# Gathering the first expert chunk from a second table, with the last tokens' rows put in by one-hot products

## The chip, the cores and the metric

The kernel runs on one core of a Trainium2 chip. The metric is the device time of one execution, in microseconds, as the median of several runs.

## The reference

A transformer block in float32 on 2 sequences of 1024 tokens with 128 features (N = 2048 tokens). First attention with 16 heads of 8 features, a relative bias added after the softmax, layer norm, residual and another layer norm. Then a mixture of experts with a fixed chunk size, and a last residual and layer norm:

```python
logits = xf @ Wr.T                                   # 8 experts
topk_vals, topk_idx = jax.lax.top_k(logits, 2)
w = softmax(topk_vals)
idx_flat = topk_idx.reshape(-1); w_flat = w.reshape(-1)
sort_idx = jnp.argsort(idx_flat)                     # 4096 rows, by expert
rev = sort_idx // 2
perm = xf[rev]
chunks = perm.reshape(8, 512, 128)                   # cut every 512 rows
h = gelu(einsum('ecd,edf->ecf', chunks, W1))         # erf form
eo = einsum('ecf,efd->ecd', h, W2).reshape(4096, 128)
out = zeros.at[rev].add(eo * w_flat[sort_idx][:, None])
```

The rows are sorted by expert and then cut into eight chunks of exactly 512, so chunk 0 holds the first 512 rows in sorted order. It goes through W1[0] and W2[0], wherever the border between experts 0 and 1 lies. Which rows stand in a chunk is known only once the counts of all experts are, that is, after the last token is routed.

## The kernel before

**Attention.** The tokens are worked on in five passes (`ITS`): three of four tiles of 128 tokens (`it` 0 to 2), two of two tiles (`it` 3 and 4; `it` 4 is `LAST`, with `LAST_TILES` = 2). A pass has four units, one for four heads each. ScalarE takes the exponentials of all scores (L645); TensorE makes scores (L768) and the products with the values (L779), and does the layer norm's and router's small products for the pass before in between.

**A pass's tail.** For each pass VectorE centres (`center`), asks GpSimd for the inverse roots (L556; GpSimd waits on `var_ready`, twice a pass), normalises, routes (`choose`) and ranks (`take_ranks`). The result for each token and each of its two experts k is a row `pay[k]` (128 features, a destination, a weight) and an index `row_idx` = expert * NR + rank. GpSimd copies the features to `pay[1]` (L569) and, when `rows_ready` comes, sends each tile of 128 rows with an indirect DMA into the table `by_rank` in device memory (L578): eight sends for a pass of four tiles, four for one of two. For pass `it` all this happens while the units of pass `it` + 1 run, and for the last pass after attention has ended. GpSimd works strictly in the order in which its instructions are written: inverse roots, copy and sends of one pass, then those of the next.

**From ranks to chunks.** In `by_rank` every expert has its own region of NR rows, filled with zeros ahead of time by one large DMA (L544). A gather (L594) reads, for each of 128 partitions, four consecutive rows from `slot_row` on, and so 512 rows for one chunk. When a group of four crosses the border between two experts, its rest must be the first rows of the next expert. So up to three rows ("heads") of each expert are copied behind the end of the expert before ("tails"): SP loads the heads that are there before the last pass (`heads_old`, L449), TensorE adds those of the last pass with one-hot products (L1009), ScalarE copies (L693), TensorE selects with `head_sel` (L1014), ScalarE copies again (L695), and GpSimd sends these 21 rows to `tail_to` (L586). VectorE computes `head_sel`, `tail_to` and `slot_row` from the counts (L1422 to L1446, in this order). GpSimd then waits for all sends and issues the eight gathers, chunk 0 to 7.

**The chunks.** `turn_rows` transposes a chunk (L979), VectorE copies it (L1451; half of chunk 0 is copied by ScalarE, L701), `first_product` multiplies by W1 into four PSUM banks (L992), ScalarE applies GELU to each (L705), `second_products` multiplies by W2 (L997), VectorE weighs (L1454) and GpSimd scatters rows into `by_slot` (L600). TensorE's order, written out by hand: turn 0, half of first product 0, turn 1, the other half, and then for c = 0 to 5: first product c+1, turn c+2, second products c. While TensorE waits for the gather it runs `keep_clock_up(n)`: n matmuls (L725) whose result nobody reads.

At the start GpSimd makes the constants (`step(...)`, 26 of them, the last one L523) and then issues three of the transfers of K's parts (L382, for `k_low_loaded`), which the first scores wait for.

Of the kernel before, what the change touches and what calls it, by code (L numbers as in the profile page):

```python
# [66 lines left out]
SAFE = 36.0  # L67
CONST_STEPS = 26

# [30 lines left out]
def build(nc, x_rows, x_t, w_qkv_t, bias_toeplitz, bias_last, gamma, beta, wr_t, w1, w2, out):  # L100
    ctx = ExitStack()
    with ctx:
# [10 lines left out]
        by_rank = nc.dram_tensor("by_rank", (NE * NR, ROWF), F32, kind="Internal").ap()  # L113
        by_slot = nc.dram_tensor("by_slot", (2 * N, E), F32, kind="Internal").ap()

# [82 lines left out]
        head_ok = sb("head_ok", [P, 1])  # L198
        head_sel = sb("head_sel", [P, NP])
        tail_rows = sb("tail_rows", [NP, ROWF])  # L200
        shift2 = sb("shift2", [P, ST])
# [15 lines left out]
        xg_t = [xt_sb[:, i * CHUNK:(i + 1) * CHUNK] for i in range(2)]  # L217
        y_g = [xt_sb[:, (2 + i) * CHUNK:(3 + i) * CHUNK].rearrange("p (t d) -> p t d", d=E) for i in range(2)]
        spare = probs[:, 2 * FC:, :].rearrange("p r n -> p (r n)")
        xg = [xg_first[c][:] if c < OWN_ROWS else  # L220
# [13 lines left out]
        aux_loaded = [sem(f"aux_loaded{i}") for i in range(6)]  # L234
        rank_zeroed = sem("rank_zeroed")
        maxima_zeroed = sem("maxima_zeroed")
        q_cleared = sem("q_cleared")
# [237 lines left out]
        def _(pool):  # L475
# [31 lines left out]
            for k in range(2):  # L507
# [47 lines left out]
            def inverse_roots(n):  # L555
                nc.gpsimd.tensor_tensor(rstd[:, 0:n], var_eps[:, 0:n], expo[:, 0:n], ALU.pow).then_inc(rstd_ready, 1)  # L556

            for it, (_, first, nt) in enumerate(ITS):
                for k in range(2):
# [16 lines left out]
                for k in range(2):  # L576
                    for t in range(first, first + nt):
                        pool.indirect_dma_start(out=by_rank, in_=pay[k][:, t, :], in_offset=None,  # L578
                                                out_offset=bass.IndirectOffsetOnAxis(ap=row_idx[:, k, t:t + 1], axis=0)
                                                ).then_inc(rows_sent, 16)  # L580

# [6 lines left out]
                                    ).then_inc(tails_sent, 16)  # L588
            pool.wait_ge(slots_known, 1)
            pool.wait_ge(rows_sent, 2 * NT * 16)  # L590
            pool.wait_ge(tails_sent, 16)

            for c in range(NE):
# [24 lines left out]
        def _(act):  # L618
# [73 lines left out]
            act.wait_ge(heads_ready, 1)  # L692
            nc.scalar.copy(heads[:], SLOTS[5][0:NH, 0:ROWF]).then_inc(heads_copied, 1)  # L693
            act.wait_ge(tails_ready, 1)
            nc.scalar.copy(tail_rows[:], SLOTS[4][0:NP, 0:ROWF]).then_inc(tails_copied, 1)  # L695

            act.wait_ge(const_step, CONST_STEPS)
            nc.scalar.activation(act_spare[:], ones[:, 0:1], ACT.Gelu)

# [20 lines left out]
        def _(pe):  # L720
# [253 lines left out]
            def turn_rows(c):  # L974
                pe.wait_ge(gathered[c], 16)
                for t in range(BLOCK):

                    at = 1 if c == 0 and t < BLOCK // 2 else c % 2
                    last = nc.tensor.transpose(bank[:, at, t * P:(t + 1) * P], xg[c][:, t, 0:E], ident[:])  # L979
                    if c == 0 and t == BLOCK // 2 - 1:  # L980
                        last.then_inc(half_turned, 1)
                last.then_inc(xg_turned, 1)
# [36 lines left out]
            keep_clock_up(6)  # L1019
            pe.wait_ge(tails_sent, 16)  # L1020
            keep_clock_up(12)
            turn_rows(0)
            keep_clock_up(2)
            first_product(0, range(FC // 2))
            turn_rows(1)
            first_product(0, range(FC // 2, FC))

            def second_products(c):
# [4 lines left out]
                if c >= HALVED:  # L1033

                    pe.wait_ge(xg_copied, c + 2)
                for t in range(BLOCK):
                    last = second_product(c, result_slot(c, t), t)
                    if t == BLOCK - 1 or piece(c, t + 1) > piece(c, t):
                        last.then_inc(chunk_done, 1)


            for c in range(NE - 2):
                first_product(c + 1, range(FC))
                turn_rows(c + 2)
                second_products(c)
# [39 lines left out]
        def _(dve):  # L1085
# [253 lines left out]
            for u in range(UNITS):  # L1339
# [13 lines left out]
                if u == 8:  # L1353
                    dve.wait_ge(bias_ready, 4)
                if u == 7:
                    take_base(1, 0)
# [38 lines left out]
                if u in SPLITS:  # L1395
# [3 lines left out]
                    for i in range(2):  # L1399
# [24 lines left out]
            own(nc.vector.tensor_tensor_scan(ends[:], counts[:], iota8[:, 0, :], 0.0, ALU.add, ALU.bypass))  # L1424

            nc.vector.tensor_tensor(tail_pos[:].rearrange("p (e j) -> p e j", j=TAIL), tail_j[:],
                                    ends[:, 0:NE - 1].unsqueeze(2).broadcast_to([P, NE - 1, TAIL]), ALU.add)
# [9 lines left out]
            nc.vector.tensor_copy(tail_to[:], tail_sum[:]).then_inc(tails_known, 1)  # L1437

            own(nc.vector.tensor_scalar(skips[:], counts[:], -1.0, float(NR), ALU.mult, ALU.add))
            own(nc.vector.tensor_tensor(slot_add[:], slot_j[:].unsqueeze(1).broadcast_to([P, NE - 1, NE]),  # L1440
                                        ends[:, 0:NE - 1].unsqueeze(2).broadcast_to([P, NE - 1, NE]), ALU.is_ge))
            own(nc.vector.tensor_tensor(slot_add[:], slot_add[:],
                                        skips[:, 0:NE - 1].unsqueeze(2).broadcast_to([P, NE - 1, NE]), ALU.mult))
            own(nc.vector.tensor_reduce(slot_sum[:], slot_add[:].rearrange("p e j -> p j e"), AX_X, ALU.add))
            own(nc.vector.tensor_tensor(slot_f[:], slot_sum[:], slot_j[:], ALU.add))
            nc.vector.tensor_copy(slot_row[:], slot_f[:]).then_inc(slots_known, 1)  # L1446

# [11 lines left out]
            for c in range(NE):  # L1459
                if c + 2 < NE:  # L1460
                    copy_rows(c + 2)
                nc.vector.tensor_copy(meta_to[:, c].unsqueeze(2), xg[c][:, :, TO:TO + 1])
                if c >= 2:
# [61 lines left out]
```

## Time and profile before

| | us |
|---|---|
| median of 3 runs | 366.98 (366.65 to 367.78) |
| profiled execution | 368.07 |
| its span | 366.1 |
| TensorE busy | 333.6 (91%) |
| ScalarE busy | 272.1 (74%) |
| VectorE busy | 134.7 (37%) |
| GpSimd busy | 110.3 (30%) |

The span is the time from the first to the last instruction; the execution's time has 1.97 us around it. Busy shares are averages over stages with different limits, so they don't say what bounds a stage; the chain that ended last and the timelines do. A timeline row gives the start, the duration (of a group: from its first start to its last end), the engine, the line and the tiles, and in brackets the engine's idle time before it with what ended it; "issue" is idle time that no wait of the profile explains.

### The profile page before, as it was taken

What the parts mean: (1) busy time and instruction counts of PE and PEld (TensorE: products, weight loads), DVE (VectorE), ACT (ScalarE), POOL (GpSimd) and SP (SyncE); (2) the same over time, 40 slices, a digit from 0 to 9 for tenths busy, and PEclk for the clock granted to TensorE, in tenths of its full rate; (3) what the DMA queues carried; (4) which work ended last, traced back from release to release, by engine and by line L of the source; (5) the groups of instructions that cost most, each with busy time, mean ns of one, the idle gap of its engine ahead of it and who ended that gap; (6) DMA issues with size and microseconds to landing.
All of it is one profiled execution on the core that took longest, in us unless ns stands there. A gap on an engine that the chain in (4) does not pass through costs nothing.

```text
span 366.1 us, 6776 instructions
## 1 busy us (share of the span) xinstructions
PE 333.6 (91%) x2750; PEld 133.5 (36%) x2753; DVE 134.7 (37%) x507; ACT 272.1 (74%) x328; POOL 110.3 (30%) x133
## 2 busy tenths in 40 slices
PE   7789999999999999999999999999378999999770
PEld 4322222222222222122222344343124667779430
DVE  4761116447734223513110742433650122322052
ACT  2699999999999999999999999999121333222014
POOL 9300260001500340200070205404256145557422
PEclk9999999999999999999999999999959999999997
DMA  4858529920270013300010000000004333222253
GB/s 137 214 164 229 131 101 377 386 99 2 59 191 18 23 38 109 99 0 3 0 53 9 2 2 31 31 3 24 9 30 138 126 112 126 94 95 87 60 205 115
DMA packets 21340, 34.14 MB, mean 93 GB/s; under 512 B 2685, under 2 KB 15100, under 8 KB 21180
## 3 DMA queue, kind: packets, MB, share of 16 engines
q1 hardware_dynamic: 15548, 16.24, 15.3%
q0 software_dynamic: 5328, 16.73, 13.5%
q10 hardware_dynamic: 432, 0.72, 0.6%
q8 instruction: 22, 0.36, 0.4%
q14 instruction: 10, 0.08, 0.1%
HBM read 13.12 MB, written 14.27 MB: 75 GB/s over the span
## 4 chain that ended last, share of the span: by engine, by line
ACT 50%; PE 34%; DMA 6%; DVE 4%; issue 2%; POOL 2%; SPq 1%; ACTq 0%; DVEq 0%; POOLq 0%
ACT probs L645 49%; PE bank L779 8%; PE s L997 7%; PE s L992 7%; PE s L768 5%; SPq L382 1%; DVE stats L1245 1%; DMA q_all<-part 1%; DMA wqkv_sb<-in_w_qkv_t 1%; DMA v_aug<-by_slot 1%; PE bank L810 1%; POOL by_rank L578 1%; PE bank L979 1%; PE bank L997 1%; DMA xg<-by_rank,slot_row 1%
## 5 line engine op out<-in xcount | busy, mean ns | idle before, releaser
L645 ACT ACTIVATE probs<-s 128x1024 f32<-128x1024 f32 x256 | 236.2, 1168 | 2.6 <-PE s L768 1.7
L779 PE MATMUL bank<-probs,v_aug 128*16 128x512 f32 (+1 forms) x1280 | 134.8, 511 | 0.6 <-ACT probs L645 0.3
L578 POOL DMA_INDIRECT by_rank<-pay,row_idx x32 | 31.2, 976 | 82.2 <-DVE pay L1337 74.0
L768 PE MATMUL s<-q_all,toep 64*128 64x256 bf16 (+1 forms) x384 | 45.9, 311 | 2.7 <-ACT probs L645 0.2
L768 PE MATMUL s<-q_all,k_all 64*128 64x512 bf16 x256 | 40.8, 382 | 3.3 <-DMA q_all<-part 1.0
L779 PEld LDWEIGHTS bank<-probs,v_aug 128*16 128x16 f32 x1280 | 24.4, 95 | 47.3 <-issue 40.4
L600 POOL DMA_INDIRECT by_slot<-xt_sb,meta_to x32 | 30.7, 960 | 27.7 <-DVE xt_sb L1454 20.3
L705 ACT ACTIVATE probs<-s 128x512 f32<-128x512 f32 x28 | 16.7, 597 | 29.1 <-PE s L992 29.1
L556 POOL TENSOR_TENSOR rstd<-var_eps,expo 128x4 f32<-128x4 f32 (+1 forms) x10 | 9.0, 899 | 81.8 <-DVE var_eps L1251 81.8
L768 PEld LDWEIGHTS s<-q_all,toep 64*128 64x128 bf16 x384 | 13.2, 94 | 47.6 <-ACT probs L645 37.8
L997 PE MATMUL s<-w_g,probs 128*128 128x128 f32 x224 | 26.3, 275 | 0.0
L997 PEld LDWEIGHTS s<-w_g,probs 128*128 128x128 f32 x224 | 25.7, 192 | 0.1
L992 PE MATMUL s<-xt_sb,w_g 128*128 128x512 f32 x56 | 25.3, 594 | 0.2 <-DVE xt_sb L1451 0.2
L768 PEld LDWEIGHTS s<-q_all,k_all 64*128 64x128 bf16 x256 | 8.9, 93 | 41.0 <-ACT probs L645 34.3
L1230 DVE RECIPROCAL rden<-bank 128x16 f32<-128x16 f32 (+1 forms) x20 | 4.8, 238 | 48.0 <-PE bank L797 48.0
L714 ACT ACTIVATE pay<-s,shift,rstd 128x128 f32<-128x128 f32 x14 | 5.2, 459 | 18.5 <-DVE shift L1484 18.3
L1224 DVE COPY out_t<-bank 128x512 f32<-128x512 f32 (+1 forms) x20 | 11.6, 581 | 19.0 <-PE bank L779 18.6
L1451 DVE COPY xt_sb<-bank 128x512 f32<-128x512 f32 (+1 forms) x8 | 5.3, 658 | 29.9 <-PE bank L979 29.9
L992 PEld LDWEIGHTS s<-xt_sb,w_g 128*128 128x128 f32 x56 | 10.1, 190 | 10.7 <-issue 10.0
L725 PE MATMUL s<-q_all,ones_bf 128*128 128x512 bf16 x32 | 9.7, 446 | 3.4 <-DVE var_eps L1251 2.2
L797 PE MATMUL bank<-ident,out_t 128*128 128x128 f32 x64 | 11.4, 290 | 0.6 <-DVE out_t L1224 0.6
L797 PEld LDWEIGHTS bank<-ident,out_t 128*128 128x128 f32 x64 | 6.6, 140 | 12.2 <-issue 10.2
(206 smaller groups left out, 296.0 us busy)
## 6 DMA issues: line engine op xcount, KB each, us to landing
by_rank<-xg POOLq DMA_DIRECT2D x1, 8580.0 KB, 27.5
w_g<-in_w SPq DMA_DIRECT2D x16, 256.0 KB, 3.1
q_all<-part SPq DMA_DIRECT2D x24, 128.0 KB, 6.0
toep<-in_bias_toeplitz SPq DMA_DIRECT2D x1, 2048.0 KB, 10.1
v_aug<-by_slot SPq DMA_DIRECT2D x4, 512.0 KB, 5.4
toep<-part SPq DMA_DIRECT2D x12, 128.0 KB, 2.4
k_all<-part SPq DMA_DIRECT2D x9, 128.0 KB, 2.8
xb<-in_x_rows POOLq DMA_DIRECT2D x1, 1024.0 KB, 7.4
```

The costliest lines, as they stand in the source:

```text
L556: nc.gpsimd.tensor_tensor(rstd[:, 0:n], var_eps[:, 0:n], expo[:, 0:n], ALU.pow).then_inc(rstd_ready, 1)
L578: pool.indirect_dma_start(out=by_rank, in_=pay[k][:, t, :], in_offset=None, out_offset=bass.IndirectOffsetOnAxis(ap=row_idx[:, k, t:t + 1] ...
L600: pool.indirect_dma_start(out=by_slot, in_=y_g[c % 2][:, t, :], in_offset=None, out_offset=bass.IndirectOffsetOnAxis(ap=meta_to[:, c, t:t ...
L645: return nc.scalar.activation(probs[:, at:at + GROUP, :], GROUPS[g % BUFS], ACT.Exp, scale=SCALE)
L705: nc.scalar.activation(h_t[c % 2][:, f, :], SLOTS[f], ACT.Gelu).then_inc(gelu_done, 1)
L725: nc.tensor.matmul(slot, ones_bf[:], q_all[:, 0, LOW], start=True, stop=True)
L768: last = nc.tensor.matmul(GROUPS[g % BUFS][:, j, i * nt * P:(i + 1) * nt * P], k_set[b][rows, pair, c * P:(c + 1) * P], q_all[rows, pair, ...
L779: last = nc.tensor.matmul(bank[OW * hh:OW * hh + VW, u % 2, 0:nt * P], v_aug[:, b * KC + c, h * VW:(h + 1) * VW], probs[:, at, i * nt * P: ...
L797: last = nc.tensor.transpose(bank[:, i, st * P:(st + 1) * P], out_t[i][:, st * P:(st + 1) * P], ident[:])
L992: nc.tensor.matmul(SLOTS[f], w1_g[c % 2][:, f * P:(f + 1) * P], xg_t[c % 2], start=True, stop=True).then_inc(hidden_ready, 1)
L997: last = nc.tensor.matmul(slot[:, t * P:(t + 1) * P], h_t[c % 2][:, f, t * P:(t + 1) * P], w2_g[c % 2][:, f, :], start=(f == 0), stop=(f = ...
L1224: nc.vector.tensor_copy(out_t[i][:, 0:nt * P], bank[:, i, 0:nt * P]).then_inc(out_copied, 1)
```

## The change

A second table `first_rows` (features only) holds the rows of all tokens but those of the last pass. It is filled with zeros by one DMA, which GpSimd issues after the sends of `it` 0. The rows of `it` 0 to 3 are sent into it by GpSimd, at 28 indirect DMAs: those of pass `it` - 1 after the copy L569 of pass `it`, with the exception of pass 3, of which three go right after its sends to `by_rank`, and one after the copy of the last pass.

In the last pass GpSimd sends two of its four tiles to `by_rank`, gathers chunk 0 from `first_rows` into `first_xg` (memory of `toep`), and sends the other two. The missing rows are put in by TensorE, straight in the transposed form that `first_product` reads: `placed_at[t]` is a 128 x 512 matrix with a one where a token's row (k = 0 or 1) has its place in chunk 0, and the product of `pay[0]` with it accumulates in the two PSUM banks; `heads_at` does the same for heads that stand behind a border. The transposition of `first_xg` adds to the same sums. VectorE computes these matrices, and `slot_row` ahead of them. A part of it (`head_place`) is made at unit 8. One more `iota` of 128 x 512 stands among the constants.

TensorE's order is: chunk 0's first product whole, two tiles of its second products, turn 1, the other two tiles, first product 1, turn 2, and then as before from c = 1 on. The table of GELU is loaded before the copy of the tails. `by_rank` is gathered in the order 1, 0, 2, ..., as chunk 0 is still needed for its destinations and weights.

```diff
+            place = sb("place", [P, BLOCK, P]) ...
+            step(nc.gpsimd.iota(place[:], pattern=[[1, BLOCK], [BLOCK, P]], base=0, channel_multiplier=0,
+                                allow_small_or_imprecise_dtypes=True))
...
+            def send_first(rows):
+                for k, t in rows:
+                    pool.indirect_dma_start(out=first_rows, in_=pay[0][:, t, 0:E], in_offset=None,
+                                            out_offset=bass.IndirectOffsetOnAxis(ap=row_idx[:, k, t:t + 1], axis=0)
+                                            ).then_inc(first_sent, 16)
...
                 nc.gpsimd.tensor_copy(pay[1][:, tiles, 0:E], pay[0][:, tiles, 0:E]).then_inc(pay_copied, 1)
                 pool.wait_ge(pay_copied, it + 1)
+                if it > 0:
+                    pool.wait_ge(first_zeroed, 16)
+                    send_first(rows_of(it - 1)[0 if it < LAST else -1:])
                 pool.wait_ge(rows_ready, it + 1)
...
+                for k, t in rows[:2]:
+                    send(k, t)
+                if it == LAST:
+                    pool.wait_ge(slots_known, 1)
+                    pool.wait_ge(first_sent, 2 * LAST_TOKENS * 16)
+                    pool.indirect_dma_start(out=first_xg, out_offset=None, in_=first_rows, ...
+                                            ).then_inc(first_gathered, 16)
+                for k, t in rows[2:]:
+                    send(k, t)
+                if it == 0:
+                    for half in range(2):
+                        pool.wait_ge(k_loaded[1][half], 96)
+                    pool.dma_start(first_rows..., xg[0]...).then_inc(first_zeroed, 16)
+                if it == LAST - 1:
+                    send_first(rows[:-1])
...
+            keep_clock_up(4)
+            for t in range(LAST_TILES):
+                pe.wait_ge(placed, t + 1)
+                place_rows(pay[0][:, LAST_TOKENS + t, 0:E], placed_at[t], t == 0)
+            pe.wait_ge(heads_placed, 1)
+            place_rows(heads_old[:, 0:E], heads_at, False)
             pe.wait_ge(sel_known, 1)
             pe.wait_ge(heads_copied, 1)
             nc.tensor.matmul(SLOTS[4][0:NP, 0:ROWF], head_sel[0:NH, :], heads[:], ...).then_inc(tails_ready, 1)
-            pe.wait_ge(tails_copied, 1)
-            keep_clock_up(6)
-            pe.wait_ge(rows_sent, 2 * NT * 16)
-            keep_clock_up(6)
-            pe.wait_ge(tails_sent, 16)
-            keep_clock_up(12)
-            turn_rows(0)
+            turn_first_rows()
             keep_clock_up(2)
-            first_product(0, range(FC // 2))
-            turn_rows(1)
-            first_product(0, range(FC // 2, FC))
+            first_product(0, range(FC))
...
                 for t in range(BLOCK):
+                    if c == 0 and t == BLOCK // 2:
+                        turn_rows(1)
                     last = second_product(c, result_slot(c, t), t)
...
+            second_products(0)
+            first_product(1, range(FC))
+            turn_rows(2)
-            for c in range(NE - 2):
+            for c in range(1, NE - 2):
...
+            for t in range(LAST_TILES):
+                ins = nc.vector.tensor_scalar(placed_at[t], place[:], sorted_at[:, 0, t:t + 1], None, ALU.is_equal)
+            own(ins)
+            for t in range(LAST_TILES):
+                nc.vector.scalar_tensor_tensor(out=placed_at[t], in0=place[:], scalar=sorted_at[:, 1, t:t + 1],
+                                               in1=placed_at[t], op0=ALU.is_equal, op1=ALU.add).then_inc(placed, 1)
...
+            nc.vector.tensor_scalar(heads_at, head_place[:], head_pos[0:NH, 0:1], None, ALU.is_equal).then_inc(heads_placed, 1)
```

`place_rows` makes two float32 products of 256 columns each, one for each PSUM bank; `turn_first_rows` makes four products with the identity.

## Rows read from the trace of the kernel before

**Rows 1.** The chain that ended last, shares of the span by engine (page, part 4)
```profile
ACT 50%; PE 34%; DMA 6%; DVE 4%; issue 2%; POOL 2%; SPq 1%; ACTq 0%; DVEq 0%; POOLq 0%
```

**Rows 2.** Waits of ScalarE, 20 to 256 us: total us, times, longest us
```profile
ACT probs L645 <- PE s L768: 0.9, 3, 0.4
```

**Rows 3.** Chain in order of time, 270 us on: start us, us, what
```profile
273.16 2.04 DMA by_rank<-tail_rows,tail_to
...
276.02 3.52 DMA xg<-by_rank,slot_row
...
280.85 1.95 PE s L992 x4
...
288.39 0.44 PE bank L979 x4
...
292.41 3.44 PE s L992 x8
...
336.66 3.58 PE s L997 x32
```

**Rows 4.** Timeline of GpSimd: start us, us, what, idle before and its releaser
```profile
222.41 1.06 POOL L578 DMA_INDIRECT by_rank<-pay,row_idx  x1 [8.29 <-DVE pay L1337]
...
234.38 0.73 POOL L556 TENSOR_TENSOR rstd<-var_eps,expo 128x2 f32<-128x2 f32 x1 [2.07 <-DVE var_eps L1251]
...
242.67 0.40 POOL L569 COPY pay<-pay 128x256 f32<-128x256 f32 x1 [4.40 <-DVE pay L1255]
251.53 1.05 POOL L578 DMA_INDIRECT by_rank<-pay,row_idx  x1 [8.46 <-DVE pay L1337]
252.88 0.96 POOL L578 DMA_INDIRECT by_rank<-pay,row_idx  x1 [0.30 <-issue]
...
259.62 0.72 POOL L556 TENSOR_TENSOR rstd<-var_eps,expo 128x2 f32<-128x2 f32 x1 [3.24 <-DVE var_eps L1251]
...
268.00 1.06 POOL L578 DMA_INDIRECT by_rank<-pay,row_idx  x1 [3.28 <-DVE pay L1337]
```

**Rows 5.** Timeline of VectorE, three stretches, same columns
```profile
19.56 0.43 DVE L1138 CAST part<-resid 128x512 bf16<-128x512 f32 x1
...
144.04 0.69 DVE L1263 TENSOR_TENSOR attn<-attn,bias_out 128x512 f32<-128x512 f32 x1
...
157.87 0.26 DVE L1230 RECIPROCAL rden<-bank 128x16 f32<-128x16 f32 x1 [3.53 <-PE bank L797]
...
235.66 0.61 DVE L1275 SCALAR_TENSOR_TENSOR y_ln<-y_ln,rstd,xb 128x128 f32<-128x128 f32 x2
...
267.84 0.17 DVE L1424 TENSOR_TENSOR_SCAN ends<-counts,iota 128x8 f32<-128x8 f32 x1
...
268.75 0.15 DVE L1431 TENSOR_SCALAR head_ok<-head_pos 128x1 f32<-128x1 f32 x1
```

**Rows 6.** Windows of 1 us: busy us of PE, PEld, DVE, ACT, POOL; clock; DMA
```profile
267.00:268.00 1.00, 0.50 (x3) 0.25 (x3) 0.90 (x7) 0.00 (x0) 0.00 (x0) 0.50 0.00 0
...
275.00:276.00 1.00, 1.00 (x5) 0.45 (x4) 0.00 (x0) 0.00 (x0) 0.00 (x0) 0.83 0.00 0
```

**Rows 7.** Timeline of ScalarE: one GELU of chunk 1
```profile
286.72 0.60 ACT L705 ACTIVATE probs<-s 128x512 f32<-128x512 f32 x1 [0.26 <-PE s L992]
```

**Rows 8.** Timeline at the start: GpSimd's iota, memset, K's parts, the first scores
```profile
8.65 0.18 POOL L505 IOTA iota<- 128x32 f32 x1
...
10.15 0.53 POOL L523 MEMSET xg<- 128x520 f32 x1
...
11.48 1.84 POOL L382 DMA_DIRECT2D k_all<-part  x3 [0.80 <-ACT part L631]
...
17.33 0.61 PE L768 MATMUL s<-q_all,k_all 64*128 64x512 bf16 x4 [1.00 <-DMA q_all<-part]
```

**Rows 9.** Time to landing of GpSimd's transfers of K at the start
```profile
DMA to landing us min/median/max: 3.1/3.5/3.9
```

**Rows 10.** DMA issues (page, part 6): KB each, us from issue to landing
```profile
by_rank<-xg POOLq DMA_DIRECT2D x1, 8580.0 KB, 27.5
```

More of the change, by code:

```diff
@@ L113, in build @@
         by_rank = nc.dram_tensor("by_rank", (NE * NR, ROWF), F32, kind="Internal").ap()
+        first_rows = nc.dram_tensor("first_rows", (NE * NR, E), F32, kind="Internal").ap()
         by_slot = nc.dram_tensor("by_slot", (2 * N, E), F32, kind="Internal").ap()
@@ L199, in build @@
         head_sel = sb("head_sel", [P, NP])
+        place = sb("place", [P, BLOCK, P])
+        head_place = sb("head_place", [NH, BLOCK, P])
+        head_j = sb("head_j", [P, 1])
+        head_in = sb("head_in", [P, BLOCK])
+        begins = sb("begins", [P, NE])
+        sorted_at = sb("sorted_at", [P, 2, LAST_TILES])
         tail_rows = sb("tail_rows", [NP, ROWF])
@@ L218, in build @@
         y_g = [xt_sb[:, (2 + i) * CHUNK:(3 + i) * CHUNK].rearrange("p (t d) -> p t d", d=E) for i in range(2)]
+        first_xg = toep[:, 0:2, :].rearrange("p h c -> p (h c)")
+        placed_at = [bias_out[:, BLOCK * t:BLOCK * (t + 1), :] for t in range(LAST_TILES)]
+        heads_at = bias_out[0:NH, BLOCK * LAST_TILES:BLOCK * (LAST_TILES + 1), :]
         spare = probs[:, 2 * FC:, :].rearrange("p r n -> p (r n)")
@@ L235, in build @@
         rank_zeroed = sem("rank_zeroed")
+        first_zeroed = sem("first_zeroed")
+        first_sent = sem("first_sent")
+        first_gathered = sem("first_gathered")
+        placed = sem("placed")
+        heads_placed = sem("heads_placed")
         maxima_zeroed = sem("maxima_zeroed")
@@ L556, in inverse_roots, with rows_of, send @@
                 nc.gpsimd.tensor_tensor(rstd[:, 0:n], var_eps[:, 0:n], expo[:, 0:n], ALU.pow).then_inc(rstd_ready, 1)
+            def send_first(rows):
[3 more added lines that the diff above has]
+                                            ).then_inc(first_sent, 16)
+            def rows_of(it):
+                _, first, nt = ITS[it]
+                return [(k, t) for k in range(2) for t in range(first, first + nt)]
+            def send(k, t):
+                pool.indirect_dma_start(out=by_rank, in_=pay[k][:, t, :], in_offset=None,
+                                        out_offset=bass.IndirectOffsetOnAxis(ap=row_idx[:, k, t:t + 1], axis=0)
+                                        ).then_inc(rows_sent, 16)
             for it, (_, first, nt) in enumerate(ITS):
+                rows = rows_of(it)
                 for k in range(2):
@@ L575, in _ @@
                 settle(pool)
[L576 to L580, printed above, removed]
+                for k, t in rows[:2]:
[3 more added lines that the diff above has]
+                    pool.wait_ge(first_sent, 2 * LAST_TOKENS * 16)
+                    pool.indirect_dma_start(out=first_xg, out_offset=None, in_=first_rows,
+                                            in_offset=bass.IndirectOffsetOnAxis(ap=slot_row[:, 0:1], axis=0)
+                                            ).then_inc(first_gathered, 16)
[4 more added lines that the diff above has]
+                        pool.wait_ge(k_loaded[1][half], 96)
+                    pool.dma_start(first_rows.rearrange("(p f r) d -> p f (r d)", p=P, r=BLOCK),
+                                   xg[0].rearrange("p t n -> p (t n)")[:, 0:BLOCK * E].unsqueeze(1).broadcast_to([P, NE * NR // (BLOCK * P), BLOCK * E])
+                                   ).then_inc(first_zeroed, 16)
+                if it == LAST - 1:
+                    send_first(rows[:-1])
             pool.wait_ge(tails_known, 1)
@@ L588, in _ @@
                                     ).then_inc(tails_sent, 16)
-            pool.wait_ge(slots_known, 1)
             pool.wait_ge(rows_sent, 2 * NT * 16)
             pool.wait_ge(tails_sent, 16)
-            for c in range(NE):
+            for c in [1, 0] + list(range(2, NE)):
                 pool.indirect_dma_start(out=xg[c].rearrange("p t n -> p (t n)"), out_offset=None, in_=by_rank,
@@ L976, in turn_rows, with place_rows, turn_first_rows @@
                 for t in range(BLOCK):
-                    at = 1 if c == 0 and t < BLOCK // 2 else c % 2
-                    last = nc.tensor.transpose(bank[:, at, t * P:(t + 1) * P], xg[c][:, t, 0:E], ident[:])
-                    if c == 0 and t == BLOCK // 2 - 1:
+                    last = nc.tensor.transpose(bank[:, c % 2, t * P:(t + 1) * P], xg[c][:, t, 0:E], ident[:])
+                last.then_inc(xg_turned, 1)
+            HALVES = [(1, slice(0, HALF_CHUNK)), (0, slice(HALF_CHUNK, CHUNK))]
+            def place_rows(rows, at, first):
+                held = at.rearrange("p t n -> p (t n)")
+                for i, cols in HALVES:
+                    nc.tensor.matmul(bank[:, i, cols], rows, held[:, cols], start=first, stop=False, skip_group_check=True)
+            def turn_first_rows():
+                pe.wait_ge(first_gathered, 16)
+                for t in range(BLOCK):
+                    cols = slice(t * P, (t + 1) * P)
+                    last = nc.tensor.matmul(bank[:, HALVES[t // 2][0], cols], first_xg[:, cols], ident[:],
+                                            start=False, stop=True, skip_group_check=True)
+                    if t == BLOCK // 2 - 1:
                         last.then_inc(half_turned, 1)
@@ L1437, in _ @@
             nc.vector.tensor_copy(tail_to[:], tail_sum[:]).then_inc(tails_known, 1)
[L1439 to L1446, printed above, removed]
             def copy_rows(c):
```

33 lines of the change are left out of this document (30 added, 3 removed).

## The prediction

> **What bounds the kernel now.** I read the trace from the end backwards. The chain that ended last is half ScalarE and a third TensorE [rows 1]. Up to 256 us it is ScalarE's exponentials: there ScalarE waits for TensorE 0.9 us in all [rows 2], so what other engines do in that stretch counts for nothing while it stays out of ScalarE's way. From 280.85 us on, the chain in order of time is TensorE without a gap until 340.24: first products (L992, 3.44 us a chunk), turns (L979, 0.44) and second products (L997, 3.58) [rows 3]. Between the two lies a serial stretch of 25 us, which the change reworks. The last two tiles go through layer norm, routing and ranks, as a relay in which VectorE waits for GpSimd's inverse roots (L556) [rows 4]. Then come four sends (L578, 1.27 us from start to start), the send of the tails, which lands after 2.04 us, and the gather of chunk 0, which starts at 276.02 and lands 3.52 later [rows 3, 4]. TensorE only fills time there, with matmuls that nobody reads.
>
> So the change can win only what lies between the ranks and 280.85, and it loses whatever it puts in front of the relay.
>
> **Removed: chunk 0's wait for the last sends and the tails.** The gather of `first_xg` needs `slot_row` and rows sent long before. GpSimd can issue it behind two sends, at 268.00 + 1.36 + 1.27 = 270.63 instead of 276.02 [rows 3, 4]. `slot_row` is known in time: `ends` (L1424) is done at 268.01, and nine steps of VectorE behind it at 0.2 us a step (L1424 starts at 267.84, L1431, five steps on, at 268.75) give about 269.9 [rows 5]. The gather lands at 270.63 + 3.52 = 274.15. It isn't last any more.
>
> **Added: the products that put in the last rows.** All times are those of the old trace. VectorE first makes four 512-wide operations from 269.8 on. A 512-wide one took 0.69 with two inputs and 0.43 as a plain conversion [rows 5]; two comparisons between those ends and two additions at 0.69 give the first tile at about 271.5 and the second at 272.1. Then come the tail arithmetic (0.7, as L1426 to L1430 now), one more comparison, `head_ok` and `head_sel`: `heads_placed` at 273.5, `sel_known` at 274.0, `tails_known` at 274.8.
> TensorE has six products of 256 columns. One of 512 columns takes 0.86 at full clock (3.44 for four), so one of 256 takes 0.43, or 0.86 at half. The granted clock was 0.50 in 267 to 268, when TensorE resumed, and it rose in 275 to 276 [rows 6], after work with some short gaps. With four filling matmuls and the placements there is no gap, so I put the rise at 273.4, in the middle. From 271.85 (four fillers behind L1009) the six products then end at 275.2; at half clock throughout it is 277.0, at full clock 274.6. The selection product follows (0.3), then ScalarE's copy: tails copied at 275.85. GpSimd sends them at about 276.4, they land at 278.4, and the gather of chunk 1 goes at 279.2 and lands at 282.8. That is 2 us later than now (276.02 + 1.27, and 3.5), and so is every later chunk's; those are not needed before 289.
> Chunk 0: from the gather's landing to the first product passed 280.85 - 279.54 = 1.3 us (turn and copy) [rows 3]. From 275.5 that gives 276.8 instead of 280.85, 4 us earlier.
>
> **Given back: the new order on TensorE.** The old order always had other work between a turn and the products that use it. Now chunk 0 runs alone. Its four first products end at 280.2; its last GELU is 0.8 behind (0.26 + 0.60) [rows 7]; two tiles of second products take 1.79, to 282.8; the turn of chunk 1 meets a gather that has just landed; then 0.44 + 1.79 + 3.44 + 0.44. The first product of chunk 2 follows straight on its turn, so it waits for a 512-wide copy, 0.69 and some 0.15 of releases. The sum is 280.2 + 0.86 + 1.79 + 0.05 + 0.44 + 1.79 + 3.44 + 0.44 + 0.85 = 289.9, with releases 290.0, where the old trace starts the same products at 292.41 [rows 3]. From here on the two orders are the same. Lead: 2.4 us (0.3 with half clock throughout, 3.0 with full clock).
>
> **Given back in front: GpSimd's queue.** This part decides. `first_rows` needs 28 more sends, and GpSimd works in order. For `it` 1 to 3 eight of them stand between the copy L569 and the sends of `by_rank`; three more stand behind those of `it` 3, ahead of the inverse root of `it` 4.
> For `it` 1 and 2 there is room or nearly so. At `it` 2 GpSimd was idle for 8.29 us where eight sends (10.2) now come, so its sends end some 2.5 later, and the next inverse root, 2.07 idle before it [rows 4], moves by 0.3 to 0.9. VectorE used that root only at 235.66 [rows 5], half a microsecond after its end; later steps of that round wait for TensorE. I cost it at nothing.
> For `it` 3 there is no room. L569 ends at 243.07. From there GpSimd had 8.46 us idle, four sends, 3.24 idle, then L556 at 259.62 [rows 4]. Now come 8 + 4 + 3 = 15 sends: 243.07 + 0.1 to 0.8 for the first release + 14 x 1.265 + 0.1 + 0.96 = 261.85 to 262.55, and L556 just behind, at 262.0 to 262.7. It is late by 2.4 to 3.1; I take 2.8. L556 is a link of the chain, so this goes into the end one for one. The single send left for `it` 4 lies in the 3.28 idle before L578 [rows 4] and is free. TensorE's longer idle time may bring the half clock a few products sooner: 0 to 0.4, I take 0.2.
>
> **Small parts.** The `iota` of 512 elements delays GpSimd's first transfers of K. The nearest rows are a memset of 520 elements with 0.53 and an `iota` of 32 with 0.18, which would be 2.9 in proportion [rows 8]. The transfers behind it are issued from 11.48 to 13.3 and land 3.1 to 3.9 after issue [rows 9]; scores begin at 17.33, when the last part of Q has landed [rows 8]. The margin is about 0.7, so an `iota` of 0.8 is free and one of 2.9 costs 2.2. I take it as free, it being nearest in size to the memset.
> The Trainium skill (GPSIMD Engine Reference, "Performance versus the Vector engine") has 769 ns for 512 elements in a tight loop; no run here shows that yet.
> The fill of `first_rows`, 8.6 MB, comes at 134 us. The old fill of the same size took 27.5 us [rows 10], and ScalarE's waits of 0.9 in all include its time [rows 2]. `it` 1 waits for the new one until about 162, with eight sends to do before 181: free. The ten VectorE steps ahead of `center(1)`, some 2 us, push the copy of unit 8 by about 1.2, and VectorE then waited 3.53 for its turn [rows 5]: free.
> Around 270 us GpSimd issues sends while VectorE runs its wide comparisons. In the old trace VectorE's scalar operation under a send was short (0.15 at 268.75), and the sends kept their pitch [rows 4, 5]; I cost it at nothing.
>
> **Sum.** Against the profiled span of 366.1 (its execution 368.07, 1.1 above the median of the runs, 366.98): + 2.8 + 0.2 - 2.4 = + 0.6. That is a span of 366.7, and 367.6 for the median of runs. What a measurement can tell from no change is about 0.3%, 1.1 us.
>
> **Rivals.**
> 1. *GpSimd's extra sends are absorbed* (shorter sends, or slack I don't see): 0 in front, lead 2.4 to 3.0, so 364.0 to 364.6. For it: GpSimd has 11.7 us of idle time in that window against 13.9 of new sends, so little is missing. Against: the sends of the old trace all have one pitch. Chance 0.15.
> 2. *The half clock lasts through the placement*: six products at 0.86, lead 0.3, + 3.0 - 0.3 = 369.7. It decides if the clock hasn't risen by 277; a rise between 274.5 and 277 gives part of it. For it: it rose only 8 us after work resumed. Against: there were gaps, now closed. Chance 0.20.
> 3. *The iota is slow*: 2.9, so 2.2 on top, 369.8. Chance 0.07.
> 4. *VectorE's wide operations and GpSimd's sends shut each other out*: five sends of this stretch meet five wide operations of 0.43 to 0.69; at 0.2 to 0.4 a pair, the tails' send and the gather of chunk 1 come 1 to 2 later, and TensorE stands at the turn of chunk 1 for as long: 368.6 to 369.6. The rows show only narrow operations (0.15), which can't settle it. Chance 0.08.
>
> The Trainium skill (SBUF — State Buffer, "SBUF: two separate sides") states rival 4 as a rule: a VectorE operation that takes both ports keeps GpSimd from writing descriptors until it ends.
>
> The forecast, 366.6 to 368.6 by the bounds of its terms (2.4 to 3.1 in front, lead 1.6 to 3.0), has 0.50. Of it 0.35 lie within 0.3% of 366.98 (up to 368.1) and 0.15 above. Rival 1 is faster by more than 0.3%; with a few ways in which both terms come out at their kind ends, faster has 0.18. Within 0.3%: 0.35 and the mild parts of rivals 2 to 4, 0.42. Slower: 0.40. A range of 365.3 to 369.7 leaves out rival 1 and the far ends of 2 and 3.
>
> **What would show it.** L556 of `it` 4 starts at about 262.4, straight behind the fifteenth send, and not at 259.6: this is the main claim. The distance from there to the first product of chunk 0 shrinks from 21.2 to about 17.4 us. The six products take 2.6 to 5.2 us by the clock of that stretch. TensorE has three new gaps (GELU, turn of chunk 1, copy of chunk 2), about 1.8 us together. From the first product of chunk 2 to the end nothing changes. If L556 stands at 259.6, rival 1 holds and the kernel is faster by over 2 us; if scores begin later than 17.4, rival 3 does.

## The result, and the profile after

| | before | changed |
|---|---|---|
| median of 5 runs, us | 367.05 (366.65 to 367.78) | 370.12 (368.90 to 370.80) |
| ratio to before | | 1.0071 (95%: 1.0057 to 1.0085) |
| profiled execution | 368.07 | 368.90 |
| its span | 366.1 | 367.2 |
| GpSimd busy | 110.3 | 140.7 |

The changed kernel is slower by 0.7%. The forecast was + 0.6 us, within what can't be told from no change; by the interval of the ratio, measured is + 2.1 to + 3.1. The difference of the two medians, + 3.07, lies at the upper end of that.

The attention of the profiled execution ended 0.78 us earlier than in the old one (its first scores began at 16.65 instead of 17.33, by when K and Q landed), so I compare distances from the copy of `it` 3 (L569 before, L605 now; 242.67 and 241.89), and call this the common frame. First the timeline of GpSimd, changed kernel (start, duration, what, idle before and its releaser), which answers to [rows 4]:

```profile
241.89 0.40 POOL L605 COPY pay<-pay 128x256 f32<-128x256 f32 x1 [4.42 <-DVE pay L1328]
242.81 1.05 POOL L580 DMA_INDIRECT first_rows<-pay,row_idx  x1 [0.53 <-POOL pay L605]
...
253.01 0.96 POOL L589 DMA_INDIRECT by_rank<-pay,row_idx  x1 [0.30 <-issue]
...
258.06 0.96 POOL L580 DMA_INDIRECT first_rows<-pay,row_idx  x1 [0.30 <-issue]
...
260.58 0.96 POOL L580 DMA_INDIRECT first_rows<-pay,row_idx  x1 [0.30 <-issue]
261.56 0.74 POOL L575 TENSOR_TENSOR rstd<-var_eps,expo 128x2 f32<-128x2 f32 x1
...
267.04 1.06 POOL L580 DMA_INDIRECT first_rows<-pay,row_idx  x1 [0.36 <-POOL pay L605]
270.06 0.97 POOL L589 DMA_INDIRECT by_rank<-pay,row_idx  x1 [1.97 <-DVE pay L1410]
271.34 1.04 POOL L589 DMA_INDIRECT by_rank<-pay,row_idx  x1 [0.30 <-issue]
272.69 0.99 POOL L622 DMA_INDIRECT toep<-first_rows,slot_row  x1 [0.30 <-issue]
273.98 0.99 POOL L589 DMA_INDIRECT by_rank<-pay,row_idx  x1 [0.30 <-issue]
...
278.11 0.90 POOL L641 DMA_INDIRECT by_rank<-tail_rows,tail_to  x1 [1.88 <-ACT tail_rows L752]
...
280.88 0.99 POOL L649 DMA_INDIRECT xg<-by_rank,slot_row  x1 [1.86 <-DMA by_rank<-tail_rows,tail_to]
```

Fifteen sends stand without a gap between the copy and the inverse root, and the root follows the last one 0.02 us behind. From copy to root it was 16.95 us, now it is 19.67: 2.72 late. Next the chain in order of time, changed kernel (start, us, what), which answers to [rows 3]:

```profile
273.82 2.78 PE bank L1041 x12
276.60 0.33 PE s L1089 x2
...
278.63 3.69 PE s L1061 x8
282.31 0.02 issue
282.34 0.61 ACT probs L759
282.94 0.14 issue
283.08 2.02 PE s L1066 x16
285.10 0.44 PE bank L1031 x4
...
291.20 0.83 issue
292.03 3.67 PE s L1061 x8
...
336.52 3.58 PE s L1066 x32
...
345.42 3.66 DMA v_aug<-by_slot
```

The first product of chunk 0 stands 36.74 behind the copy, where it stood 38.18 behind: 1.44 earlier, although the relay is 2.72 later. TensorE then waits 0.77 for the GELU and 0.83 for the copy of chunk 2. Its last product ends at 340.10 against 340.24, which is 0.64 later in the common frame. Up to here the forecast of + 0.6 holds. Behind it comes the load of `v_aug` from `by_slot`, which in the same view of the kernel before is longer:

```profile
345.60 4.07 DMA v_aug<-by_slot
```

It took 3.66 to 4.07 us in the profiles of all kernels here, with and without the change, so I take these 0.4 for scatter. The rest is in the last microseconds. Each engine ends the program with an instruction called DRAIN. The view of the end of the program (instructions of the closing barrier: minimum, median, maximum ns; first and last start in us), of the kernel before:

```profile
L102 POOLq DRAIN  x1: 7182/7182/7182, 358.7 to 358.7; - x1
...
L102 SPq DRAIN  x1: 13/13/13, 363.7 to 363.7; - x1
```

and of the changed kernel:

```profile
L102 POOLq DRAIN  x1: 8815/8815/8815, 358.1 to 358.1; - x1
...
L102 SPq DRAIN  x1: 13/13/13, 363.1 to 363.1; - x1
```

All engines meet in a barrier at the end. SP reaches it at 363.7 (363.1 in the changed kernel), when the last output has landed. GpSimd's part, a drain, goes on to 365.9 (366.9). Nobody in the kernel waits for it but the barrier, and it sets the end of both. It is 1.63 us longer in the changed kernel.

The sum in the common frame is + 0.64 to TensorE's end, - 0.4 for the load and + 1.63 for the drain, so + 1.8. That is less than the measured 2.1 to 3.1, and this execution of the changed kernel was the fastest of its five (368.90, the median is 370.12). A second profile of nearly the same kernel (e4 below, 369.73) has its drain start 116.7 behind the copy, against 116.0 before, and so comes to + 0.7 + 1.6 = + 2.3. The two causes thus account for 1.8 to 2.3 us; where the rest of the medians' difference lies, 0.8 to 1.3 us, is shown by no profile here.

### The profile page after: what moved, and what is told of

Its sections match the earlier page's. It is cut to its first block, busy times and chain, and to the rows that moved or that the text cites. A ratio compares the mean times of both kernels' runs of the same rounds, so it can differ in the third digit from the quotient of the medians.

```text
span 367.2 us, 6823 instructions
## 1 busy us (share of the span) xinstructions
PE 331.9 (90%) x2746; PEld 135.0 (37%) x2749; DVE 139.3 (38%) x528; ACT 271.9 (74%) x328; POOL 140.7 (38%) x164
## 4 chain that ended last, share of the span: by engine, by line
ACT 43%; PE 38%; POOL 8%; DVE 3%; issue 3%; DMA 3%; ACTq 0%; DVEq 0%; POOLq 0%; SPq 0%
ACT probs L700 42%; PE bank L833 9%; PE s L1066 7%; PE s L1061 7%; PE s L822 6%; POOL first_rows L580 3%; PE bank L843 1%; PE bank L864 1%; POOL by_rank L589 1%; DMA v_aug<-by_slot 1%; PE bank L1066 1%; DMA k_all<-part 1%; PE s L1126 1%; POOL k_all L500 1%; DVE stats L1318 1%
## 5 line engine op out<-in xcount | busy, mean ns | idle before, releaser
L580 POOL DMA_INDIRECT first_rows<-pay,row_idx x28 | 27.3, 973 | 18.3 <-DMA first_rows<-xg 9.8
L1061 PEld LDWEIGHTS s<-xt_sb,w_g 128*128 128x128 f32 x56 | 10.1, 191 | 11.7 <-issue 11.1
```

Source lines behind the costliest of these rows:

```text
L580: pool.indirect_dma_start(out=first_rows, in_=pay[0][:, t, 0:E], in_offset=None, out_offset=bass.IndirectOffsetOnAxis(ap=row_idx[:, k, t:t ...
L1061: nc.tensor.matmul(SLOTS[f], w1_g[c % 2][:, f * P:(f + 1) * P], xg_t[c % 2], start=True, stop=True).then_inc(hidden_ready, 1)
```

## Experiments

The loss has two places in the trace, the late root and the long drain. The reading to be tested is that the 28 extra sends make both: the root by where they stand in GpSimd's order, the drain by their number. What "Theory A" and "Theory B" are is said anew in each expectation. All times of kernels are medians. The kernel before ran beside each group: 367.55 in the first (e1 to e4), 367.53 in the second (e5 to e8), 367.65 in the third (e9, e10) and 367.50 in the last.

**e1: 28 extra sends in GpSimd's idle stretches of the kernel before.**

```diff
+            def send_extra(n):
+                for _ in range(n):
+                    i = len(extras); extras.append(i)
+                    k, t = i % 8 // 4, i % 4
+                    pool.indirect_dma_start(out=extra[i // 8], in_=pay[0][:, t, 0:E], in_offset=None,
+                                            out_offset=bass.IndirectOffsetOnAxis(ap=row_idx[:, k, t:t + 1], axis=0)
+                                            ).then_inc(extra_sent, 16)
...
+                if it == 1:
+                    send_extra(16)           # behind the copy
...
+                if it < 2:
+                    send_extra((8, 4)[it])   # behind the sends
```

> The kernel before, with 28 extra indirect sends of GpSimd (copies of rows into tables that nobody reads), all in stretches where GpSimd is idle: 8 behind the sends of it 0, 16 behind the copy of it 1, 4 behind the sends of it 1. Theory A (the end of the program waits for a GpSimd drain, 7.2 us in the old profile and 8.8 in the changed one, that grows with the number of its DMAs, here 98 of 178 instead of 30 more): the drain takes about 8.7 us and the kernel is 1.5 us slower, 368.6, although no send stands on the path. Theory B (the drain's length has another cause, the late end of something of the changed kernel): drain 7.2, time 367.1. Theory C (extra sends cost on the path even in idle stretches): the inverse root of the last pass is later than 259.6.

Measured 369.41, ratio 1.0052 (1.0039 to 1.0065). From copy (242.22) to the last pass's root (259.17) it is 16.95 as before, and the drain, in the same view as above, is 2.2 us longer:

```profile
L102 POOLq DRAIN  x1: 9387/9387/9387, 358.0 to 358.0; - x1
```

The cost of 1.9 us with no send on the path is the drain's. Theory A holds in kind, but the drain is 0.7 longer than the 8.7 it said, and the size per DMA doesn't fit yet (79 ns here, 56 for the 29 more in the changed kernel).

**e2: the changed kernel without the three sends ahead of the relay.** The rows of these three tiles are missing from chunk 0. The wait for `first_sent` is lowered by the three.

```diff
-                if it == LAST - 1:
-                    send_first(rows[:-1])
```

> The changed kernel without the three sends into the second table that stand ahead of the last pass's first inverse root; the rows of these three tiles are missing from chunk 0. Theory A (these sends delay the relay one for one): the root is no longer behind a send, as eight and four sends end some 1 us before it is asked for; the relay begins 2.7 us earlier and the kernel takes 370.1 - 2.7 - 0.2 (drain) = 367.2. Theory B (the added time comes from elsewhere, the new order on TensorE or the clock): under 1 us is gained, 369.2 or more.

Measured 367.16, ratio 0.9992 (0.9980 to 1.0003). The root is asked for and made at once, 16.96 behind the copy. The drain is 8.57. Against the changed kernel's 370.12 it gains 3.0 us, as theory A had it (2.7 and 0.2).

**e3: all 28 sends kept, but spread over idle stretches.**

```diff
+                if it == 3:
+                    send_first(rows_of(2)[:3])    # behind the second root
...
-                    send_first(rows_of(it - 1)[0 if it < LAST else -1:])
+                    send_first({1: rows_of(0), 2: [], 3: rows_of(2)[3:], 4: rows_of(3)[2:]}[it])
...
+                if it == 1:
+                    send_first(rows)              # behind the sends of it 1
                 if it == LAST - 1:
-                    send_first(rows[:-1])
+                    send_first(rows[:2])
```

> The changed kernel with all 28 sends into the second table kept but moved to GpSimd's idle stretches: 8 behind the copy of it 1, 8 right behind the sends of it 1, 3 behind the second root of it 3, 5 behind its copy, 2 behind its sends, 2 behind the last copy. Theory A: the relay's first root is asked for and made without delay, so 2.7 us are gained, and the drain stays at 8.8: 367.4, about as the kernel before. Theory B (the number of sends costs, not their place): 370.1 as the changed kernel.

Measured 367.29, ratio 0.9989 (0.9979 to 1.0000). Timeline of GpSimd, e3 (columns as above):

```profile
257.30 0.96 POOL L580 DMA_INDIRECT first_rows<-pay,row_idx  x1 [0.30 <-issue]
259.05 0.72 POOL L575 TENSOR_TENSOR rstd<-var_eps,expo 128x2 f32<-128x2 f32 x1 [0.79 <-DVE var_eps L1328]
```

GpSimd now idles 0.79 us before the root and waits for VectorE, as it should. The drain is 8.815 as in the changed kernel. Same work, another place, 2.8 us: for the root, what counts is where the sends stand.

**e4: the iota behind the first transfers of K.**

```diff
-            step(nc.gpsimd.iota(place[:], ...))
...
             spread(pool, 0, 1, 2, LOW, k_low_loaded)
+            nc.gpsimd.iota(place[:], ...).then_inc(place_made, 1)
```

> The changed kernel with the iota of 512 elements behind GpSimd's first transfers of K instead of ahead of them. Theory A (the iota of 0.58 us is hidden, as forecast): no difference, 370.1 within 0.4. Theory B (these transfers are the last to land, as the chain of the changed profile has it): up to 0.6 us gained, 369.5.

Measured 369.89, ratio 1.0065 (1.0052 to 1.0079), beside 1.0071 for the changed kernel: no difference that can be told. The `iota` takes 0.58 us. Rival 3 falls.

**e5: the kernel before with a second fill of 8.6 MB, and no sends.**

```diff
+                if it == 0:
+                    pool.dma_start(extra.rearrange(...), xg[0]....broadcast_to([P, NE * NR // (BLOCK * P), BLOCK * E])
+                                   ).then_inc(extra_sent, 16)
```

> The kernel before with one more fill of 8.6 MB by GpSimd behind the sends of it 0, into a table that nobody reads. The 28 sends alone made GpSimd's last drain 2.2 us longer (79 ns each), the changed kernel's 28 sends, gather and fill together only 1.6. Theory A (the drain works through what earlier DMAs left over, and a fill makes GpSimd clear a part of it ahead of time): the drain gets shorter by 0.5 to 0.7, 6.5 to 6.7 us, and the kernel is as fast or up to 0.6 faster than before. Theory B (each DMA costs the same): 7.25 and no difference. Both: the inverse roots stay where they were, so contention by the fill is not what slows the changed kernel.

Measured 367.49, ratio 0.9993 (0.9984 to 1.0003), with a drain as long as before, to the nanosecond:

```profile
L102 POOLq DRAIN  x1: 7182/7182/7182, 358.2 to 358.2; - x1
```

The root stands 16.94 behind the copy, so no contention by the fill shows. Neither theory has the drain right: it got neither shorter nor 0.07 longer.

**e6: one tile of second products behind the turn of chunk 2** (on top of e3).

```diff
                 for t in range(BLOCK):
                     if c == 0 and t == BLOCK // 2:
                         turn_rows(1)
+                    if c == 0 and t == BLOCK - 1:
+                        first_product(1, range(FC))
+                        turn_rows(2)
                     last = second_product(c, result_slot(c, t), t)
...
             second_products(0)
-            first_product(1, range(FC))
-            turn_rows(2)
```

> The kernel with the sends spread, and one more step moved on TensorE: the last of the four tiles of second products of chunk 0 stands behind the turn of chunk 2, where TensorE waits 0.83 us for VectorE's copy. Theory A (the stall sits on TensorE's path and the tile of 0.89 us fits into it): first products of chunk 2 start 0.8 us earlier, 367.3 - 0.8 = 366.5. Theory B (something else, such as chunk 1's gather, is late next): no gain.

Measured 366.99, ratio 0.9981 (0.9968 to 0.9994); e3 had 0.9989, and the intervals overlap. In this profile the clock rose later, and the six products took 3.67 us instead of e3's 2.78, so its path can't be compared as a whole. From the first product of chunk 0 to that of chunk 2 it is 12.74 us, against 13.40 in e3 and in the changed kernel. The chain of e6:

```profile
277.71 3.69 PE s L1065 x8
...
290.45 3.61 PE s L1065 x8
```

The stall is filled, worth 0.66 on this stretch; of the kernel's time, the runs can't tell the gain from none.

**e7: the clock kept up** (on top of e3).

```diff
             turn_outputs(UNITS - 1)
+            keep_clock_up(6)
...
-            keep_clock_up(3)
+            keep_clock_up(6)
             route_ranks(LAST)
+            keep_clock_up(5)
```

> The kernel with the sends spread, and 14 more filling matmuls between attention's end and the ranks of the last pass, so that TensorE's clock may not fall before the placement. Theory A (the half clock costs on the six products and what is ahead of them): granted clock 1.00 in the placement, first product of chunk 0 up to 1 us earlier, 366.3. Theory B (the placement waits for VectorE's comparisons and for heads_placed anyway, which end about when the six products do): under 0.4 gained. If the fillers themselves run at half clock they can delay the ranks by up to 1 us: slower.

Measured 366.47, ratio 0.9972 (0.9961 to 0.9984). Windows of 1 us (busy of PE, PEld, DVE, ACT, POOL with counts; granted clock; DMA share; GB/s), first e3:

```profile
264.00:265.00 1.00, 0.94 (x3) 0.03 (x1) 0.93 (x9) 0.10 (x1) 0.47 (x2) 0.50 0.00 0
...
271.00:272.00 1.00, 1.00 (x5) 0.49 (x4) 1.00 (x2) 0.99 (x2) 0.81 (x1) 0.72 0.22 75
```

then e7:

```profile
264.00:265.00 1.00, 0.48 (x7) 0.24 (x7) 0.61 (x5) 0.20 (x1) 0.47 (x2) 1.00 0.00 0
...
271.00:272.00 1.00, 1.00 (x5) 0.89 (x6) 0.93 (x5) 0.00 (x0) 0.69 (x2) 1.00 0.43 49
```

With the fillers the clock stays at 1.00 from 250 us on in this execution. From copy to the first product of chunk 0 it is 33.88 us instead of 34.61: 0.73 gained, between the two theories. The intervals of e3 and e7 just overlap, so it is this distance that carries the reading. More isn't there, as the timeline of TensorE in e7 shows: at full clock it is the placement that waits, 1.45 us for VectorE's sums of one-hot rows:

```profile
268.35 1.04 PE L783 MATMUL s<-q_all,ones_bf 128*128 128x512 bf16 x4
270.83 1.99 PE L1047 MATMUL bank<-bias_out,pay 128*128 128x256 f32 x8 [1.45 <-DVE bias_out L1536]
```

**e8: both together.** Diffs as in e6 and e7.

> Both of the last two edits together. If both act on the same path without meeting, their gains add: 367.3 - 0.8 - 0.5 = 366.0, which is faster than the kernel before (367.5) by 0.4%. If chunk 1's gather becomes what TensorE waits for at its turn, the clock's part is lost: 366.5.

Measured 365.94, ratio 0.9957 (0.9945 to 0.9970), clear of e3. From copy to the first product of chunk 2 it is 46.80 us (242.02 to 288.82), against 48.01 in e3 (242.10 to 290.11): 1.21 gained, 0.55 of it up to chunk 0 and 0.66 behind it. The gains add.

**e9: the kernel before with the 28 sends and the fill.** The diffs of e1 and e5 in one; the fill stands behind the first eight extra sends.

> The kernel before with the 28 extra sends of the first experiment and the extra fill together, nothing of it on the path. GpSimd's last drain was 7.18 us before, 9.39 with the sends, 7.18 with the fill, and 8.82 in the changed kernel, which has sends, fill and one gather. Theory A (a fill among the sends shortens the drain): 8.8, and the time 369.0. Theory B (the two don't meet, and the changed kernel's lower figure has another cause): 9.4, 369.4.

Measured 368.30, ratio 1.0025 (1.0008 to 1.0043), and the drain lies between those of before and of e1:

```profile
L102 POOLq DRAIN  x1: 8080/8080/8080, 358.1 to 358.1; - x1
```

Adding a fill takes 1.3 us off the drain. Theory A holds in kind, not in size (8.1, not 8.8). e9 and the changed kernel have 28 and 29 more indirect DMAs than the kernel before, but of all their indirect DMAs 85 and 94 stand behind their last fill; at 82 ns each these 9 are 0.74, which is the difference of the two drains (8.815 - 8.080).

**e10: the fillers of e7 in the kernel before.**

> The kernel before with the 14 filling matmuls of the clock experiment and nothing else. If the clock's gain has nothing to do with the change, it shows here too: the products for the heads (1.93 us for eight at half clock) take 1.0, but GpSimd's four sends stand behind the ranks and end at 272.85 whether or not the tails are ready, so the first gather is not earlier: 0 to 0.4 gained, 367.2. If it gains 1 us as with the sends spread, the best version owes its lead to the fillers alone: 366.5.

Measured 367.33, ratio 0.9994 (0.9979 to 1.0009). No gain that can be told. The clock is at 1.00 from 267 to 273 us, where TensorE makes the heads' products, but the first gather stands 33.39 behind the copy, and 33.35 in the kernel before: in the old order GpSimd's sends hide what TensorE does. The clock's gain belongs to the new order.

**e11 and e12: e8 with one more plain DMA of GpSimd, late.** `n` is 33 (8.6 MB) in e11 and 1 (0.26 MB) in e12; nobody reads it.

```diff
                 if it == 1:
                     send_first(rows)
+                    pool.dma_start(unread.rearrange("(p f r) d -> p f (r d)", p=P, r=BLOCK)[:, 0:n],
+                                   xg[0]....broadcast_to([P, n, BLOCK * E])).then_inc(unread_filled, 16)
```

> The fastest version so far (sends spread, tile moved, clock kept up) with one more fill of 8.6 MB by GpSimd behind the sends of it 1, into a table that nobody reads. The drains seen so far fit 7.18 us + 0.082 for every indirect DMA beyond 74 behind the last fill: 73 behind it gave 7.18, 65 gave 7.18, 85 gave 8.08, 91 gave 8.57, 94 gave 8.82, 101 gave 9.39. Here 70 stand behind the new fill. Theory A (that rule): drain 7.18, 1.63 us gained, 365.9 - 1.6 = 364.3. Theory B (the drain follows the number of all DMAs, or the fill must come early): 8.8 or more and no gain.

> The same with a small transfer of 0.26 MB (2 KB for each of 128 partitions) in place of the fill. Theory A1 (any plain DMA of GpSimd behind which few indirect ones stand is enough): drain 7.18, 364.3. Theory A2 (the size of the fill matters, as it takes many places in GpSimd's queue): drain 8.8 or little less, 365.9.

e11 took 364.16, ratio 0.9901 (0.9886 to 0.9916); e12 366.30, ratio 0.9973 (0.9960 to 0.9985). Their drains, first e11:

```profile
L102 POOLq DRAIN  x1: 6853/6853/6853, 355.5 to 355.5; - x1
```

then e12:

```profile
L102 POOLq DRAIN  x1: 8898/8898/8898, 355.2 to 355.2; - x1
```

The late fill takes 1.96 us off the drain and 1.8 off the kernel; the small transfer adds 0.08 to the drain, as one more indirect DMA would. Theory A holds for e11, with a drain still 0.33 shorter than the 7.18 it said, and A2 for e12. e11 is the fastest of all, 1.0% faster than the kernel before, with no part of the computation left out.

## Why the forecast was right up to TensorE's end, and wrong at the end

| step of the prediction | forecast | found |
|---|---|---|
| last pass's root late, behind the fifteenth send | 2.4 to 3.1, taken 2.8 | 2.72; e2 and e3 give back 3.0 and 2.8 |
| chunk 0's gather right behind two sends | 2.63 behind the first | 2.63 |
| six products of the placement | 2.6 to 5.2, taken 3.35 with the clock's rise in the middle | 2.78, the clock rose at their start; 3.67 in e6 |
| first product of chunk 0, from the root | 17.4 | 17.07 |
| GELU, copy of chunk 2 | 0.8 and 0.85 | 0.77 and 0.83 |
| TensorE's end | + 0.6 | + 0.64 |
| iota of 512 elements | free up to 0.8 | 0.58, free |
| fill of 8.6 MB, steps at unit 8 | free | free (e5: 367.49) |
| "From the first product of chunk 2 to the end nothing changes" | 0 | + 0.23 for chunk 2's first products (3.67 instead of 3.44), + 1.63 for the drain |

The last row is the step that failed: the prediction put the end of the program at nothing, and GpSimd's drain there grew by 1.63 us. I read the chain of waits to its last instruction and took the 5 us behind it as fixed. They are not: the page's chain ends with ScalarE's last output at 360.97, but the span of 366.1 ends with GpSimd's drain, which began at 358.7 and which the view of the closing barrier would have shown before. With it the sum would have been 367.6 + 1.6 = 369.2, had I known its price; no row of the old trace has one. Within 0.3% had a chance of 0.42 and slower 0.40; it became slower. At the ratio of 1.0071 the old median of 366.98 becomes 369.6, at the very edge of the range of 365.3 to 369.7; the measured median itself, 370.12, is outside. That the range was even this wide is owed to rivals that didn't occur, so the near hit is luck.

The + 0.64 at TensorE's end is in part luck too. The front cost 2.72 where I had 2.8 and 0.2 for the clock, the lead at chunk 2's first product was 2.32 where I had 2.4, and the 0.23 of chunk 2 make up for the difference. Two of the prediction's sums are slightly off: the fifteen sends add up to 261.94 to 262.64, not 261.85 to 262.55, and by its own times for the six products (277.0 against 275.2) the lead at half clock is 0.6, not 0.3. Neither changes the forecast. The `iota` took 0.58 us, under the 769 ns that the prediction names.

Of the rivals, the first (sends absorbed) falls: the root was late by the 15 pitches. The second (half clock throughout) falls too, as the windows of the changed kernel show (columns as in e7):

```profile
272.00:273.00 1.00, 1.00 (x4) 0.37 (x4) 0.96 (x3) 0.79 (x2) 0.69 (x2) 0.50 0.12 37
273.00:274.00 1.00, 1.00 (x5) 0.54 (x4) 1.00 (x2) 0.95 (x2) 0.70 (x2) 0.73 0.14 46
274.00:275.00 1.00, 1.00 (x7) 0.87 (x6) 0.90 (x6) 0.00 (x0) 0.97 (x1) 1.00 0.57 172
```

The clock rose in 273 to 274, just where TensorE's placement begins. The third falls by the `iota`'s 0.58 us and by e4. The fourth, mutual exclusion of VectorE's wide operations and GpSimd's sends, no run tests alone; in the trace it shows at most in hundredths: the timeline of VectorE in the changed kernel

```profile
271.78 0.88 DVE L1527 TENSOR_SCALAR bias_out<-place,sorted_at 128x512 f32<-128x512 f32 x2
272.69 1.41 DVE L1530 SCALAR_TENSOR_TENSOR bias_out<-place,sorted_at,bias_out 128x512 f32<-128x512 f32 x2
```

has the comparisons at 0.44 each, under sends of 1.04 and 0.99 where 0.96 is usual. The Trainium skill (SBUF — State Buffer, "SBUF: two separate sides") has GpSimd unable to write descriptors while a VectorE operation in a mode that uses both ports runs. No view here says which of these operations are of that kind; if the comparisons of 0.44 us are, this trace shows under 0.1 us of it for each send.

The size of two terms was off by little: VectorE's comparisons take 0.44, where I had 0.43 to 0.69, and the send of the tails came 8.05 behind the first send of the last pass (278.11 - 270.06), forecast 276.4 - 268.00 = 8.4. Chunk 1 was in time: TensorE shows no gap at its turn.

## What to carry to other kernels

An engine that works in order and off the critical path still has a schedule: before adding work to it, add up its idle time between two points at which the critical chain needs it (here 11.7 us against 13.9 of new sends), and place each piece in a stretch with room; the same 28 sends cost 2.8 us in one place and nothing on the path in another, where only their part of the drain is left. Read the end of the span as closely as its middle: the last instruction of the chain is not the end of the program, and an engine's drain behind it can be on the path of all. When a chunk is pulled forward to run alone, the waits that others used to cover come back; move a piece of its own later work into each, as e6 does.

## What the runs showed of the hardware

In this program GpSimd's drain at the end grows with its indirect DMAs, by 0.082 us each in most of these runs (0.079 from the kernel before to e1), and a large plain DMA of GpSimd can take away the part of those that stood before it. Its length doesn't depend on when it starts: five kernels with the same DMAs have 8.815 us at starts between 355.1 and 358.1. Counting the indirect DMAs behind the last fill: 70 gave 6.85 us (e11), 85 gave 8.08 (e9), 91 gave 8.57 (e2), 94 gave 8.82 (the changed kernel, e3, e6 to e8) and 101 gave 9.39 (e1). These five lie on one line, 7.18 + 0.082 (n - 74). The kernel before and e5, with 73 and 65, both gave 7.18, where the line has 7.10 and 6.45, so the rule isn't whole; why e5 gains nothing from its fill is open, and so is what the drain does. On the size of the fill two points are known: 8.6 MB issued at 201.70 us does it, 0.26 MB at the same place doesn't and adds 0.083 us itself.
